# A fused attention and expert layer: search compares moved to ScalarE, the residual to a DMA, q and k parts read from PSUM

**Profiler page.** How to read it: one execution, slowest core, us unless ns; L and a number is a source line. 1 busy time by engine, 2 the same in 40 slices (tenths; PEclk the granted TensorE clock), 3 DMA queues, 4 the chain that set the end, 5 groups by cost and what they waited for, 6 DMA issues and landing times.

```text
span 261.3 us, 5054 instructions
## 1 busy us (share of the span) xinstructions
PE 193.5 (74%) x1835; PEld 137.4 (53%) x1835; DVE 176.1 (67%) x528; ACT 116.5 (45%) x224; POOL 109.2 (42%) x103
## 2 busy tenths in 40 slices
PE   0587144558568559869899897998999969999940
PEld 0376122435356346556667566575675844776620
DVE  4696899875863896786757867576678484845113
ACT  7561000152443734735555553545455544555810
POOL 5625600010101140751483874848538487260800
PEclk9995555555555957999999999997999988999995
DMA  6023442033376230551454644636446273040357
GB/s 193 20 60 122 124 132 90 1 103 87 110 213 177 87 112 20 155 156 28 110 99 125 134 98 114 106 100 119 91 122 127 49 157 72 13 43 6 30 140 194
DMA packets 32029, 26.38 MB, mean 101 GB/s; under 512 B 3428, under 2 KB 29188, under 8 KB 32004
## 3 DMA queue, kind: packets, MB, share of 16 engines
q1 hardware_dynamic: 25940, 21.53, 27.8%
q0 software_dynamic: 5632, 4.33, 12.3%
q10 hardware_dynamic: 432, 0.20, 0.3%
HBM read 17.24 MB, written 8.45 MB: 98 GB/s over the span
## 4 chain that ended last, share of the span: by engine, by line
PE 32%; DVE 13%; DMA 4%; issue 4%; POOL 3%; ACT 1%; POOLq 1%; DVEq 0%; SPq 0%; ACTq 0%
PE gate_ps L1252 6%; PE gate_ps L1261 5%; PE up_ps L1254 4%; DVE row_m L856 3%; PE pv_ps L1206 3%; POOL expert_sum L525 3%; DMA expert_sum<-y_sb,tok_index 2%; DMA sums<-expert_sum 2%; DVE tok_local L955 2%; PE up_ps L1236 2%; DVE xg_scaled L966 2%; DVE before L951 2%; PE misc_ps L1080 1%; PE nat_ps L1160 1%; PE misc_ps L1271 1%
## 5 line engine op out<-in xcount | busy, mean ns | idle before, releaser
L856 DVE TENSOR_REDUCE row_m<-nat_ps 128x2 f32<-128x512 f32 (+1 forms) x96 | 64.4, 684 | 21.6 <-PE nat_ps L1167 16.1
L654 ACT ACTIVATE probs<-tr_ps 128x512 f32<-128x512 f32 x96 | 55.7, 595 | 40.9 <-PE tr_ps L1185 21.9
L525 POOL DMA_INDIRECT expert_sum<-y_sb,tok_index x32 | 51.1, 1598 | 47.9 <-ACT y_sb L646 40.5
L486 POOL TENSOR_TENSOR qk_parts_sb<-qk_rest,qk_parts_sb 128x512 bf16<-128x512 f32 x7 | 8.4, 1207 | 67.4 <-ACT qk_parts_sb L572 67.4
L513 POOL DMA_INDIRECT xg<-token_table,tok_index x32 | 31.6, 987 | 11.9 <-issue 9.0
L984 DVE SCALAR_TENSOR_TENSOR silu<-tanh_g,gate_ps 128x512 f32<-128x512 f32 x16 | 11.0, 686 | 22.7 <-ACT tanh_g L669 22.7
L1167 PE MATMUL nat_ps<-k_aug,q_aug 128*128 128x128 bf16 x128 | 24.7, 244 | 0.0
L1165 PE MATMUL nat_ps<-k_aug,q_aug 72*128 72x128 bf16 x128 | 24.3, 241 | 0.3 <-DVE row_m L856 0.3
L1183 PE MATMUL tr_ps<-q_aug,k_aug 128*128 128x128 bf16 x128 | 23.5, 236 | 1.3 <-ACT probs L654 1.1
L1185 PE MATMUL tr_ps<-q_aug,k_aug 75*128 75x128 bf16 x128 | 23.6, 236 | 0.0
L1206 PE MATMUL pv_ps<-probs,v_aug 128*32 128x256 f32 x256 | 22.7, 429 | 0.4 <-ACT probs L654 0.2
(11 more groups left out here) (180 smaller groups left out, 396.2 us busy)
## 6 DMA issues: line engine op xcount, KB each, us to landing
q_aug<-qk_parts SPq DMA_DIRECT2D x48, 96.0 KB
k_aug<-qk_parts SPq DMA_DIRECT2D x48, 96.0 KB
qk_parts<-qk_parts_sb SPq DMA_DIRECT2D x24, 128.0 KB, 1.9
w_sb<-w SPq DMA_DIRECT2D x24, 128.0 KB
token_table<-xn SPq DMA_DIRECT2D x4, 272.0 KB, 2.6
x_nat<-x SPq DMA_DIRECT2D x4, 256.0 KB, 3.8
expert_sum<-x_bias SPq DMA_DIRECT2D x4, 256.0 KB, 2.6
xg<-token_table,tok_index POOLq DMA_INDIRECT x32
```

The lines of the kernel that those rows point to most:

```text
L525: pool.indirect_dma_start(out=acc[:, :], out_offset=bass.IndirectOffsetOnAxis(ap=tok_index[:, e, s:s + 1], axis=0), in_=y_sb[:, e % 2, s, ...
L654: act.activation(probs[:, s % 6, :], tr_ps[s % 2][:], ACT.Exp).then_inc(exp_up, 1)
L856: dve.tensor_reduce(dst, nat_ps[v % 2][:].rearrange("p (h k) -> p h k", h=heads), AX_X, ALU.max).then_inc(nat_max, 1)
```

**Old kernel.**

| what | before |
|---|---|
| time, median of 3 runs | 263.74 us (263.01 to 264.94) |
| profiled execution, time and span | 263.11 us, 261.3 us |
| busy: PE, DVE, ACT, POOL | 193.5, 176.1, 116.5, 109.2 us |
| 34 to 52 us (lead-in of the search): PE, DVE, ACT busy; granted clock | 9.1, 16.6, 1.6 us of 18.0; 0.50 |
| 52 to 72 us (search inside steps): PE, DVE, ACT; clock | 13.1, 13.9, 7.6 us of 20.0; 0.50 |
| 104 to 180 us (experts): PE, DVE, ACT; clock | 66.2, 55.6, 40.5 us of 76.0; 1.00 |
| one compare of the search on DVE (L822), one count on PE (L1093) | 346 ns, 188 ns |
| one maxima reduction on DVE (L856), one exponential on ACT (L654) | 684 ns, 595 ns |

**Task.**

```python
xn = _layernorm(x)                                  # x: (8, 256, 128) f32
h = xn @ W1 + b1                                    # 16 heads of 8; q, k, v
w = softmax(causal(q @ k.T / sqrt(8)))
attn = (w @ v) @ Wp + bp
scores = softmax(xn.reshape(2048, 128) @ wg)        # 8 experts
top_scores, sel = jax.lax.top_k(scores.T, 512)      # 512 tokens for each expert
routed = xt[sel] * top_scores                       # then silu(r @ w1) * (r @ w3) @ w2
moe = zeros.at[sel].add(routed_out)
return x + attn + moe
```

**Patch.** The compare of a round moves from DVE to ACT: the sign of (score half minus candidate), summed along the row, with the score's 30 bits split into two 15-bit halves that are searched one after the other (15 rounds each). The update becomes one DVE instruction on the path and one beside it. In a step, PE now counts the first round before the "tr" matmuls, ACT compares the second round after the exponential, and DVE settles the second round at the end of the step. The first bf16 part of q and k is taken by ACT straight from PSUM, and DVE's "rest" too reads PSUM, with the scale folded into the q weights; from batch 2 on, "rest" moves from the step after the projection into the step of the projection itself. The sum in DRAM starts as a copy of x by a DRAM to DRAM DMA instead of POOL's x plus bias; the bias is split into three bf16 rows by nine small POOL instructions and added by one more PE matmul behind each projection. The core of the diff (declarations, waits renamed, and the order of the preparation left out):

```diff
-            def store_acc(i):
-                tiles = slice(CT * i, CT * i + CT)
-                sp.wait_ge(x_bias_up, 1)
-                sp.dma_start(acc.rearrange("(t p) e -> p t e", p=P)[:, tiles], x_bias[:, tiles]).then_inc(acc_out, 16)
+            def copy_residual(i):
+                rows = slice(CT * P * i, CT * P * (i + 1))
+                sp.dma_start(acc[rows], x.rearrange("b s e -> (b s) e")[rows]).then_inc(acc_out, 16)
...
             pool.wait_ge(bias_up, 1)
-            for c in range(CHUNKS):
-                pool.wait_ge(x_in[c], 16)
-            pool.tensor_tensor(x_bias[:], x_nat[:], bias_row[:].unsqueeze(1).broadcast_to([P, TILES, E]),
-                               ALU.add).then_inc(x_bias_up, 1)
+            pool.tensor_copy(bias_parts[:, 0], same).then_inc(bias_step, 1)
...
+            pool.tensor_tensor(bias_rows[:], bias_mix[:], bias_rest[:], ALU.add).then_inc(bias_rows_up, 1)
...
-            def scale_q(n, ps):
-                act.activation(qk_f[:, n % 2, 0], ps, ACT.Identity, bias=bq_scaled[:],
-                               scale=INV_SQRT_D).then_inc(q_f_up, 1)
-            def take_k(n, ps):
-                return act.activation(qk_f[:, n % 2, 1], ps, ACT.Identity, bias=bqk_sb[:, 1:2]).then_inc(k_f_up, 1)
-            def first_part(n):
-                act.wait_ge(q_f_up, n + 1)
-                act.wait_ge(k_f_up, n + 1)
+            def first_part(n, q_ps, k_ps):
                 if n >= 2:
                     act.wait_ge(parts_out[n % 2], 16 * PARTS * (n // 2))
-                act.activation(qk_parts[:, n % 2, :, 0], qk_f[:, n % 2], ACT.Copy).then_inc(part0_up, 1)
+                act.activation(qk_parts[:, n % 2, 0, 0], q_ps, ACT.Identity, bias=bq_scaled[:]).then_inc(part0_up, 1)
+                act.activation(qk_parts[:, n % 2, 1, 0], k_ps, ACT.Identity, bias=bqk_sb[:, 1:2]).then_inc(part0_up, 1)
             def second_part(n):
-                act.wait_ge(rest_up, n + 1)
+                act.wait_ge(rest_up, 2 * n + 2)
...
+            def compare(k):
+                half, r = divmod(k, HALF_BITS)
+                act.wait_ge(search, k + 1)
+                if r == 0:
+                    act.wait_ge(key_up, half + 1)
+                unit = 2.0 ** (HALF_BITS - 1 - max(r - 1, 0) - HALF_BITS * half)
+                with nc.allow_low_precision(reason="a sum of 128 signs is a whole number up to 128"):
+                    act.activation(sides[:], (high, order_key)[half][:], ACT.Sign, bias=cand[:], scale=1.0 / unit,
+                                   accum_out=count[:]).then_inc(counted, 1)
...
-            take_misc(("m0", 0))
+            for k in range(LEAD_BITS):
+                compare(k)
+                if k == HALF_STEPS - 1:
+                    take_misc(("m0", 0))
             for n in range(B):
                 for s in range(STEPS):
+                    for k in bits_at(n, s)[:1]:
+                        compare(k)
                     exp_unit(n, s)
+                    for k in bits_at(n, s)[1:]:
+                        compare(k)
...
-                        scale_q(b, ff_ps[0][:, 0:S])
-                        take_k(b, ff_ps[0][:, S:2 * S])
-                        first_part(b)
+                        first_part(b, ff_ps[0][:, 0:S], ff_ps[0][:, S:2 * S])
...
+            def scale_wq():
+                dve.wait_ge(w_in, 48)
+                dve.tensor_scalar(bq_scaled[:], bqk_sb[:, 0:1], INV_SQRT_D, None, ALU.mult).then_inc(bq_up, 1)
+                dve.tensor_scalar(wqk_sb[:, 0, :], wqk_sb[:, 0, :], INV_SQRT_D, None, ALU.mult).then_inc(wq_up, 1)
+            def rest(n, q_ps, k_ps):
+                if n == 0:
+                    dve.wait_ge(bq_up, 1)
                 if n >= 2:
                     dve.wait_ge(part2_up, n - 1)
-                dve.tensor_tensor(qk_rest[:, n % 2], qk_f[:, n % 2], qk_parts[:, n % 2, :, 0],
-                                  ALU.subtract).then_inc(rest_up, 1)
+                for i, ps, bias in ((0, q_ps, bq_scaled[:]), (1, k_ps, bqk_sb[:, 1:2])):
+                    dve.wait_ge(part0_up, 2 * n + 2 if n > 0 else i + 1)
+                    dve.scalar_tensor_tensor(out=qk_rest[:, n % 2, i], in0=ps, scalar=bias,
+                                             in1=qk_parts[:, n % 2, i, 0], op0=ALU.add,
+                                             op1=ALU.subtract).then_inc(rest_up, 1)
...
-            def try_bit(k):
-                dve.wait_ge(search, k + 1)
-                dve.tensor_scalar(cmp[:], scoresT[:], cand[:].bitcast(F32), 0.0, ALU.is_ge, ALU.add,
-                                  accum_out=count[:]).then_inc(counted, 1)
-                if k + 1 < BITS:
-                    dve.tensor_tensor(cand_next[:], cand[:], bits_i[:, k + 1:k + 2],
-                                      ALU.bitwise_or).then_inc(next_up, 1)
+            def split_scores():
+                dve.wait_ge(scT_ps, 1)
+                bits = misc_ps[:, 0:P].bitcast(I32)
+                dve.tensor_scalar(high_int[:], bits, HALF_BITS, None, ALU.logical_shift_right).then_inc(key_step, 1)
+                dve.tensor_scalar(low_int[:], bits, (1 << HALF_BITS) - 1, None, ALU.bitwise_and).then_inc(key_step, 1)
+                dve.wait_ge(key_step, 1)
+                dve.tensor_copy(high[:], high_int[:]).then_inc(key_up, 1)
+                dve.wait_ge(half_up, 2)
+                dve.wait_ge(key_step, 2)
+                dve.tensor_scalar(low[:], low_int[:], 2.0 ** -HALF_BITS, None, ALU.mult).then_inc(search, 1)
             def settle_bit(k):
+                half, r = divmod(k, HALF_BITS)
                 dve.wait_ge(count_ps, k + 1)
-                dve.scalar_tensor_tensor(out=reject[:], in0=ff_ps[1][:, 0:1], scalar=CAP - 0.5,
-                                         in1=bits_f[:, k:k + 1], op0=ALU.is_lt, op1=ALU.mult).then_inc(rejected, 1)
-                dve.wait_ge(rejected, k + 1)
-                if k + 1 < BITS:
-                    dve.wait_ge(next_up, k + 1)
-                    base = cand_next
-                else:
-                    base = cand
-                dve.tensor_tensor(cand[:], base[:], reject[:], ALU.bitwise_xor).then_inc(search, 1)
-            def search_step(k):
-                if k > 0:
-                    settle_bit(k - 1)
-                try_bit(k)
+                dve.wait_ge(half_up, 2 + k)
+                out = cand if r < HALF_BITS - 1 else (high_limit, low_limit)[half]
+                step = search if out is not high_limit else high_up
+                dve.scalar_tensor_tensor(out=out[:], in0=ff_ps[1][:, 0:1], scalar=2.0 * CAP - TOKENS - 1,
+                                         in1=cand_half[:], op0=ALU.is_lt, op1=ALU.add).then_inc(step, 1)
+                if r < HALF_BITS - 1:
+                    dve.wait_ge(search, k + 2)
+                    dve.tensor_scalar(cand_half[:], cand[:], 2.0, -0.5, ALU.mult, ALU.add).then_inc(half_up, 1)
+                elif half == 0:
+                    dve.memset(cand[:], CAND_FIRST).then_inc(search, 1)
+                    dve.wait_ge(high_up, 1)
+                    dve.scalar_tensor_tensor(out=order_key[:], in0=high[:], scalar=high_limit[:], in1=low[:],
+                                             op0=ALU.add, op1=ALU.add).then_inc(key_up, 1)
+                    dve.memset(cand_half[:], CAND_FIRST - 0.5).then_inc(half_up, 1)
...
             make_scores()
-            dve.wait_ge(scT_ps, 1)
-            dve.tensor_copy(scoresT[:], misc_ps[:, 0:P]).then_inc(search, 1)
-            dve.wait_ge(bits_up, 3)
+            split_scores()
             for v in range(LEAD):
                 if v > 0:
-                    search_step(v - 1)
+                    settle_bit(v - 1)
                 max_unit(0, v)
                 if v == HALF_STEPS - 1:
                     split_m(0, 0)
+                if v == HALF_STEPS:
+                    dve.wait_ge(bias_ps, 1)
+                    dve.tensor_tensor(bias_row[:], tr_ps[0][:, S:S + E], bp_sb[:], ALU.add).then_inc(bias_up, 1)
...
-                    for k in bits_at(n, s)[:1]:
-                        search_step(k)
                     if nat_at(n, s):
                         max_unit(*nat_at(n, s))
-                    for k in bits_at(n, s)[1:]:
-                        search_step(k)
-                    if qk_at(n, s, 1) is not None:
-                        rest(qk_at(n, s, 1))
+                    for k in bits_at(n, s)[:1]:
+                        settle_bit(k)
+                    if qk_at(n, s, 0) is not None:
+                        rest(qk_at(n, s, 0), ff_ps[0][:, 0:S], ff_ps[0][:, S:2 * S])
                     if maxima_at(n, s, 0):
...
                     if s == 11:
                         take_o(n, 0)
+                    for k in bits_at(n, s)[1:]:
+                        settle_bit(k)
                     g = STEPS * n + s
                     if g == MARK:
...
+                if n == 0:
+                    pe.wait_ge(bias_rows_up, 1)
                 for u in range(2):
```

(157 more changed lines are left out.)

10 lines of the change are left out of this document (removed).

**Estimate beforehand.** Up to about 100 us the chain through the scores, the search and its ranks sets the pace, after that PE. The sum 263.7 - 4 - 2 + 7.5 + 1.5 gave about 266.7 us, between 257 and 273.

**Effect.** Change in run time: +2.3%.

| what | before | after |
|---|---|---|
| time, median of 4 runs each, same chip | 264.23 us (263.01 to 264.94) | 271.12 us (268.59 to 276.81) |
| profiled execution, time and span | 263.11 us, 261.3 us | 272.48 us, 270.7 us |
| busy: PE, DVE, ACT, POOL | 193.5, 176.1, 116.5, 109.2 us | 199.8, 161.1, 126.9, 108.8 us |

After to before is 1.0234, with a 95% interval of 1.0126 to 1.0342: the changed kernel is slower by 2.3%.

What follows compares the result with a forecast made beforehand.

Steps and rivals of the forecast that it cites:

- About 4 us ahead of the search: Before the search: scores outside POOL's addition return 3.9 us, early q and k parts 0.5, split halves cost 0.6.
- Ten rounds of the lead-in return about 2 us: Search rounds before the steps: without DVE's compare, a round falls from 1.32 to 1.1 us; ten return about 2.
- The ten steps cost about 7.5 us more: Search steps: two rounds become one serial chain and "rest" delays the second update; three steps go from 10.5 to about 13 us.
- 'rest' ahead of the marks in step 10, and sixteen more bias matmuls, about 1.5 us: Step 10 and the projections: "rest" ahead of the marks plus sixteen bias matmuls on busy PE cost about 1.5 us.
- The gap is filled by work that PE and ACT had to do anyway, 258 us: Rival, in the steps: three stay at 10.5 us, earlier gains stand, about 258 us; faster by over 1% had chance 0.3.

Runs made afterwards that it cites:

- the best kernel with the new search: The changed kernel with "rest" one step later, no bias matmuls, and ACT's second compare ahead of the exponential: 260.07 us (259.78 to 261.3).

**Why the direction and the mechanism were right, and three terms were off.**

The prediction was 266.7 us, slower by 1.1%; measured were 271.12 against 264.23 us, slower by 2.3% (interval 1.3 to 3.4%). The forecast said slower, for the reason that the runs confirm. In its sum the ten steps of the search came out as forecast. The lead-in returned almost nothing where 2 us were expected, the stretch behind the search lost 8.9 us where 1.5 were, and a gain of over 2 us ahead of the search, which the sum did not have, made up for part of that; that the number came as near as it did is in that part luck.

**Main cause.** "rest" (what is left of q and k after their first bf16 part, on DVE) was moved into the step of the projection, ahead of the second search update in DVE's in-order list. There it waits for PE's projection and two ACT instructions: five waits, 20.3 us together, up to 4.4 us each. With "rest" put one step later, and everything else of the change kept, the kernel took 266.73 us in place of 274.02; the kernel before took 264.84 on that chip. That one line of order is 7.3 of the 9.2 us that the change lost there. By the traces it is worth 3.4 us in the ten steps of the search (40.4 to 37.0) and at least 3.4 us after them (176.0 us against 179.4 and 184.0 in two executions of the changed kernel).

**Second cause.** The sixteen bias matmuls have only 3 rows each, yet two of them add 0.60 us to a batch's projection on PE in four of the eight batches and 0.48 in a fifth; in two others PE would have waited as long without them. Taking them out (the output then lacks the bias) returned 5.0 us from the changed kernel and 3.4 us once "rest" was moved; both edits together returned 10.7 us.

Point by point:

- *"About 4 us ahead of the search": the reason right, the sum too small.* The scores instruction no longer runs inside POOL's 4.49 us and takes 0.29 us. With x copied by DMA and POOL's addition gone, and nothing else changed in the kernel before, the first compare came at 28.3 us in place of 32.5, and the kernel took 260.33 us against 263.11. The Trainium skill, "SBUF — State Buffer", "Who interferes with whom", says that a DVE instruction with two SBUF inputs contends with a GpSimd instruction that reads SBUF, and that of two that want the shared ports the one issued first holds them for its whole length; the traces agree, with scores that end at 30.47 us, just after POOL's 30.32, where they ran under POOL, and take 0.29 us without it. What the sum left out is the order of the preparation: PE now turns the third and fourth quarters of the normalized x both before it makes their logits, and idles 0.25 us ahead of each, not 0.69, and DVE no longer waits for the bias row ahead of the scores. In an execution with PE as fast there as in the kernel before (granted clock 0.96 from 15 to 20 us and 0.50 from 20 to 24 in both) the scores of the new program start at 23.9 us, not 26.3, and the first compare comes 6.5 us earlier. No run has this order alone.
- *"Ten rounds of the lead-in return about 2 us": not returned.* A round in a row did fall to 0.97 us from 1.32. But from the first compare to step 0 the changed kernel took 15.0 us against 14.2, and 13.9 us in three other kernels with the new search, where it began at 26.0 to 28.3 us, not 24.3. One round took 4.0 us, 2.2 before, because ACT, now in the chain of the search, must also take the turned maxima from PE and send them off between two compares; and the first round, at 24.3 us, took 2.0 us, as its count stood in PE's list behind maxima matmuls that waited for the load of k until 24.9 us. The changed kernel's timeline of ACT there:

```profile
30.18 0.40 ACT L666 ACTIVATE sides<-high,cand 128x128 bf16<-128x128 f32 x1 [0.47 <-DVE cand L862]
...
32.32 0.37 ACT L620 ACTIVATE mT<-misc_ps 24x256 bf16<-24x256 bf16 x1 [1.65 <-PE misc_ps L1249]
32.72 1.40 ACTq L631 DMA_DIRECT2D q_aug<-mT  x1
34.17 0.40 ACT L666 ACTIVATE sides<-high,cand 128x128 bf16<-128x128 f32 x1 [1.47 <-issue]
```

- *"The ten steps cost about 7.5 us more": right.* They took 40.4 us against 33.6, so 6.8 more, and one step with a projection 6.6 us where 7.1 was forecast. The cost has two halves: 3.4 us is the place of "rest", and about as much is the second compare behind the exponential. With "rest" moved and no bias matmul, putting the compare ahead of the exponential brought the ten steps from 36.7 to 33.1 us, in one trace each.
- *"'rest' ahead of the marks in step 10, and sixteen more bias matmuls, about 1.5 us": the step that failed.* From step 10 to the last normalization of attention the kernel took 179.4 us against 170.4, so 8.9 us more. Against that, moving "rest" returned 3.4 us in the trace, and taking the bias matmuls out 2.1 us, or 3.0 with "rest" moved; against a second execution of the changed kernel, which took 184.0 us there, the first two differences are 8.0 and 6.7 us. By the times, the bias matmuls are worth 3.4 to 5.0 us, and the rows of PE account for 2.9. The marks (which tokens are chosen) began at 85.2 us in place of 80.8, although the search itself ended 1.9 us earlier (78.8 against 80.6); the ranks behind them began at 89.5 us, 89.3 before, and 87.1 with "rest" moved, so of the 4.3 us that "rest" waited there about 2 were lost. "rest" of step 16 then waited another 3.0 us ahead of a normalization. The prediction priced the bias matmuls as small and looked at one late "rest" only.
- *"The gap is filled by work that PE and ACT had to do anyway, 258 us": did not happen.* The update stood behind "rest" in DVE's list, the next compare and count wait for the update, and the steps grew.

Not settled: 2 to 4 us behind the search, less than the 4.6 us between two executions of the changed kernel. With "rest" moved and no bias matmul, the stretch behind step 10 still took 173.0 us, and 174.1 with the compare ahead of the exponential, against 170.4 before and 169.8 with the copy alone. In the profiles the granted clock from 100 to 240 us is 0.97 and 0.98 in these last two and 0.90 to 0.94 in every kernel that holds the new search, so more of the work ran at the lower of the two levels (1.2 GHz, not 2.4). What holds the clock there was not isolated. It also fits that the copy alone, 2.8 us below the kernel before, gains about as much as the best kernel with the new search, 3.0 below (neither adds the bias): the new search, even in its better order, was not shown to return anything to the end.

**What to carry to other kernels.**

Moving an instruction to where its inputs are made is free only if nothing urgent stands behind it in the same in-order list: look up when its last input arrives, and put it behind all that is ready earlier (7.3 us here, for one step's delay). A matmul of three rows costs what the gap to the next work shows, however small its arithmetic, wherever the engine had no wait to put it into (0.60 us for two of them here, in four batches of eight, and nothing in two). And when a chain moves to another engine, look for what else that engine does between two links of the chain: an exponential, a DMA issue.

**What the runs showed of the hardware that was not expected.**

PE's speed ahead of the search differs between executions of the same instructions. Sixteen small matmuls of the scores, first in the changed kernel and then in the one with "rest" moved, whose program is the same up to there:

```profile
15.10 1.95 PE L1100 MATMUL gate_ps<-wg_sb,xnT 128*128 128x8 f32 x16
```

```profile
15.84 3.58 PE L1100 MATMUL gate_ps<-wg_sb,xnT 128*128 128x8 f32 x16
```

The first compare then comes at 24.3 or at 28.3 us, a difference of 4.0 us that is neither kernel's; two more executions of that program stand at 26.0 us. It hides in the comparison of the two spans (270.7 and 266.9), whose stretches behind the first compare differ by 7.9 us. Yet the granted clock reads 1.00 from 15 to 20 us in both, so ahead of the search the durations of the matmuls tell the speed, and the column of the clock does not.

A compare on ACT of 128x128 took 0.40 us, and the reading of its sum another 0.19 us, against 0.35 and 0.09 on DVE. The Trainium skill, "ScalarE: Activation LUTs", "Rules for kernel authors", gives about 0.3 us for an ACTIVATE and 0.83 ns for an element, an estimate of 0.41 us for 128; the trace agrees for the instruction itself. ACT did no other work for the 1.40 us in which it issued the maxima's DMA.
